# Router batches, a third scatter under way, pair 0's values spread by TensorE, and new instruction orders in a linear-attention and mixture-of-experts kernel

## What was changed

Five batches instead of six; one set of three semaphores for the scatters of the first four batches, so that scatter n waits for scatter n-3, across batches too, and no such wait in the last batch; pair 0's values are replicated by 16 matmuls of PE with a 0/1 matrix (`copiers`, loaded by SP) into banks 6, 4, 5 and 6, and multiplied by DVE in four pieces; pair 1's transposes go to bank 5; the orders of the first four turns are written out on all engines, and the orders of the drain, router and first 24 slots are other ones on all engines.

```
-BATCHES = ((0, 2), (2, 5), (5, 8), (8, 11), (11, 14), (14, 16))
+BATCHES = ((0, 2), (2, 5), (5, 8), (8, 12), (12, 16))
...
-        TURNS = [2] * (len(BATCHES) - 1) + [1]
-        scattered = [[sem(f"scattered{q}_{turn}") for turn in range(TURNS[q])] for q in range(len(BATCHES))]
+        UNDER_WAY = 3
+        PACED = 4 * BATCHES[-2][1]
+        scattered = [sem(f"scattered{turn}") for turn in range(UNDER_WAY)]
+        last_scattered = sem("last_scattered")
...
-                    if g >= TURNS[q] > 1:
-                        pool.wait_ge(scattered[q][g % 2], 16 * (g // 2))
+                    n = 4 * BATCHES[q][0] + g
+                    if n < PACED:
+                        need(pool, scattered[n % UNDER_WAY], 16 * (n // UNDER_WAY))
...
                 if k == 1:
+                    sp.dma_start(copiers, a["con"][:, C_REP:].rearrange("p (v c) -> p v c", v=DV)).then_inc(wo_ld, 16)
                     sp.dma_start(packed[:, wo_at:], a["packed"][:, wo_at:]).then_inc(wo_ld, 16)
...
-                if k >= 2:
+                if k >= 3:
                     replicate_v(k - 2)
...
+            def replicate_v(piece):                 # on PE
+                pe.wait_ge(v_sb, 1)
...
+                for b in range(2):
+                    for j in range(2):
+                        ins = pe.matmul(bank[COPY_BANKS[piece]][b * KD:(b + 1) * KD, j * T:(j + 1) * T],
+                                        copiers[:, 2 * piece + j, :], vt[:, 0, b * T:(b + 1) * T], start=True, stop=True)
+                ins.then_inc(copied, 1)
...
+            def first_keys():                       # on DVE
+                dve.wait_ge(k_done, 1)
+                dve.tensor_scalar(o_rs[:, :], bank[1][:, 0:T], bias[:, B_K:B_K + 1], None, ALU.add).then_inc(multiplied, 1)
+
+            def outer_piece(piece):
...
+                ins = dve.tensor_tensor(kv[:, 0, :].rearrange("p (v t) -> p v t", v=DV)[:, rows, :],
+                                        o_rs[:, :].unsqueeze(1).to_broadcast([P, 2, T]),
+                                        bank[COPY_BANKS[piece]][:, :].rearrange("p (v t) -> p v t", v=2), ALU.mult)
```

More of the change, by code:

```diff
@@ L83, in constants @@
     c[:, C_128:C_128 + NTILE] = P * np.arange(NTILE)[None]
+    col = np.arange(KD)
+    for v in range(DV):
+        c[:, C_REP + v * KD:C_REP + (v + 1) * KD] = (r[:, None] // DV == col[None] // DK) & (r[:, None] % DV == v)
     return c
@@ L1218, in _ @@
             transpose_rows(14)
+            logits(12)
             logits(13)
@@ L1223, in _ @@
             turn(0)
+            turn(1)
             hidden(0)
+            turn(2)
+            hidden(1)
+            back(0)
             prefix(4)
-            turn(1)
-            turn(2)
-            back(0)
-            hidden(1)
+            hidden(2)
             turn(3)
-            prefix(5)
-            hidden(2)
+            turn(4)
             back(1)
-            turn(4)
             hidden(3)
@@ L1337, in evacuate_ht @@
                 need(act, k_done, i - 1)
-                act.activation(ht[:, i % 2, :], bank[0][:, :], ACT.Copy).then_inc(ht_done, 1)
+                act.activation(ht[:, i % 2, :], bank[5 if i == 1 else 0][:, :], ACT.Copy).then_inc(ht_done, 1)
             def evacuate_v(i):
@@ L1425, in _ @@
             take_turned, relu, rstd_out, weigh, expert_step = phase_c_act(act)
-            for k in range(PAIRS):
+            rstd_first(0)
+            copy_wz()
+            rstd_first(1)
+            evacuate_ht(0)
+            evacuate_ht(1)
+            evacuate_v(0)
+            evacuate_v(1)
+            evacuate_q(0)
+            z_abs_of(0)
+            z_exp_of(0)
+            z_log_of(0)
+            sig_exp_of(0)
+            gate_sum(0)
+            rstd_first(2)
+            sig_log_of(0)
@@ L1428, in on @@
+            decay_of(0)
+            z_abs_of(1)
+            evacuate_ht(2)
+            sig_of(0)
+            gate_sum(1)
+            evacuate_q(1)
+            z_exp_of(1)
+            sig_exp_of(1)
+            sig_log_of(1)
+            z_log_of(1)
+            evacuate_v(2)
+            sig_of(1)
+            z_abs_of(2)
+            rstd_first(3)
+            decay_of(1)
+            gate_sum(2)
+            z_exp_of(2)
+            for k in range(4, PAIRS):
                 def on(s):
@@ L1811, in _ @@
             split_bias, slot_table, relu, rows_out, norm_out, expert_step = phase_c_dve(dve)
-            for k in range(PAIRS):
+            stats_first(0)
+            var_first(0)
+            stats_first(1)
+            var_first(1)
+            scale_rest()
+            copy_projections()
+            first_keys()
+            stats_first(2)
+            var_first(2)
+            outer_piece(0)
+            log_sigmoid(0)
+            outer_piece(1)
+            outer_piece(2)
+            outer_piece(3)
+            scan(0)
+            stats_first(3)
+            var_first(3)
+            log_sigmoid(1)
+            copy_ffn()
+            for k in range(4, PAIRS):
                 def on(s):
                     return k >= s
-                if on(0):
-                    stats_first(k)
-                if k == 2:
-                    var_first(k)
+                stats_first(k)
                 if on(5):
                     norm_heads(k - 5)
-                if on(3):
-                    outer_product(k - 3)
+                outer_product(k - 3)
                 if on(5):
                     residual(k - 5)
-                if on(3):
-                    scan(k - 3)
-                if on(2):
-                    log_sigmoid(k - 2)
+                scan(k - 3)
+                log_sigmoid(k - 2)
                 if on(5):
                     stats_second(k - 5)
-                if k != 2:
-                    var_first(k)
-                if k == 0:
-                    copy_projections()
-                if k == 1:
-                    scale_rest()
-                if k == 2:
-                    copy_ffn()
+                var_first(k)
                 if on(5):
@@ L2109, in _ @@
             scatter(0, 3, 4)
+            sum_x(15)
             scatter(0, 4, 5)
@@ L2149, in _ @@
             scatter(3, 11, 12)
+            scatter(3, 12, 13)
+            scatter(3, 13, 14)
+            scatter(3, 14, 15)
+            scatter(3, 15, 16)
             scatter(4, 0, 1)
```

611 lines of the change are left out of this document (317 added, 294 removed).

## The program it belongs to

```
h = ln(x);  q, k, v, g = h@Wq, h@Wk, h@Wv, h@Wg
gk = log_sigmoid(h@gk_w1@gk_w2 + gk_b2) / 16
S_t = exp(gk_t) * S_(t-1) + k_t v_t ;  o_t = q_t S_t        # per head, over the 256 tokens
x1 = x + (rms(o) * silu(g)) @ Wo ;  x1 = x1 + gelu(ln(x1)@W1 + b1)@W2 + b2
x  = layernorm(x + x1)
```

## The kernel as it stood

| what | value |
|---|---|
| median of 3 runs | 471.61 us (470.70 to 471.92) |
| the profiled execution's own time | 472.68 us |
| its span, first to last instruction | 470.9 us |
| mean granted TensorE clock | 0.961 |
| busy: PE, DVE, ACT, POOL | 421.5, 367.0, 341.5, 324.5 us |

### One profiled run, no edit

One profiled execution on the slowest core, in us unless ns is written; L12 is line 12 of the kernel. 1 busy time (PEld: TensorE's weight loads), 2 busy tenths in 40 slices (PEclk: granted clock), 3 DMA queues, 4 the chain that ended last, 5 costly groups with the idle time before them and its releaser, 6 DMA issues. The chain is left out here.

```text
span 470.9 us, 10480 instructions
## 1 busy us (share of the span) xinstructions
PE 421.5 (90%) x2778; PEld 338.9 (72%) x2778; DVE 367.0 (78%) x1207; ACT 341.5 (73%) x976; POOL 324.5 (69%) x298
## 2 busy tenths in 40 slices
PE   5958999999989999899999998489995999999993
PEld 3425666666666666577877878388995999999993
DVE  4378999999989889744887788688774677787874
ACT  2558688888888887697689877575872677777772
POOL 1137699999998999746226665645777877777775
PEclk9979999999999999999998999579998899999998
DMA  6476555656565645070001116346572986677620
GB/s 164 122 180 150 134 135 135 145 146 152 141 153 128 147 118 128 0 222 3 2 13 47 42 47 214 91 121 181 167 231 66 268 239 193 192 200 199 197 68 20
DMA packets 44666, 62.40 MB, mean 133 GB/s; under 512 B 6702, under 2 KB 30129, under 8 KB 42560
## 3 DMA queue, kind: packets, MB, share of 16 engines
q1 hardware_dynamic: 40000, 52.92, 44.1%
q0 software_dynamic: 4320, 8.47, 5.0%
q10 hardware_dynamic: 288, 0.34, 0.3%
HBM read 48.45 MB, written 13.71 MB: 132 GB/s over the span
## 5 line engine op out<-in xcount | busy, mean ns | idle before, releaser
L583 POOL DMA_INDIRECT expert_regions<-row_buffers,row_i x64 | 61.6, 963 | 55.5 <-DMA expert_regions<-row_buffers,row_i 22.4
L928 POOL DMA_INDIRECT out_rows<-h2t x71 | 70.6, 995 | 32.3 <-issue 26.4
L747 PE MATMUL bank<-ew,h2t 128*128 x568 | 80.9, 286 | 4.0 <-DVE h2t L879 3.2
L731 PE MATMUL bank<-h2t,slab 128*128 128x128 f32 x568 | 79.7, 285 | 0.5 <-ACT h2t L765 0.5
L2043 POOL TENSOR_TENSOR states<-states,queries 128x1024 f32<-128x1024 f32 x32 | 75.0, 2365 | 5.0 <-DVE states L1786 5.0
L747 PEld LDWEIGHTS bank<-ew,h2t 128*128 128x128 f32 x568 | 70.4, 195 | 8.4 <-issue 6.4
L1786 DVE TENSOR_TENSOR_SCAN states<-bank,kv 128x512 f32<-128x512 f32 x64 | 72.9, 1203 | 0.5 <-issue 0.4
L731 PEld LDWEIGHTS bank<-h2t,slab 128*128 128x128 f32 x568 | 72.0, 199 | 1.4 <-issue 0.7
L1063 PE MATMUL bank<-states,con 128*128 128x256 f32 x256 | 60.4, 381 | 0.2 <-POOL states L2043 0.2
L1063 PEld LDWEIGHTS bank<-states,con 128*128 128x128 f32 x256 | 47.4, 190 | 7.2 <-POOL states L2043 1.1
L1029 PE MATMUL bank<-ht,wc 128*64 128x256 f32 x320 | 45.2, 412 | 6.0 <-DVE kv L1777 4.5
(11 more groups left out here) (201 smaller groups left out, 881.5 us busy)
## 6 DMA issues: line engine op xcount, KB each, us to landing
slab<-in_slabs SPq DMA_DIRECT2D x71, 258.0 KB
kv<-values_by_head SPq DMA_DIRECT2D x32, 512.0 KB, 6.4
h2t<-expert_regions SPq DMA_DIRECT2D x71, 65.0 KB
x_sb<-in_x SPq DMA_DIRECT2D x32, 128.0 KB, 6.1
values_by_head<-row_buffers SPq DMA_DIRECT2D x16, 256.0 KB, 2.1
out_rows<-h2t POOLq DMA_INDIRECT x71
expert_regions<-row_buffers,row_i POOLq DMA_INDIRECT x64, 2.4
expert_regions<-pad_record SPq DMA_DIRECT2D x9, 65.0 KB, 4.9
```

The costliest lines, as they stand in the source:

```text
L583: pool.indirect_dma_start(out=regions, out_offset=bass.IndirectOffsetOnAxis(ap=row_i[:, q, g:g + 1].bitcast(U32), axis=0), in_=rec[:, ring ...
L731: ins = pe.matmul(to[:, at:at + P], slab[:, item % SLABS_C, c * P:(c + 1) * P], c_xwt[:, s, :], start=True, stop=True)
L747: ins = pe.matmul(bank[7][:, 0:D], c_ht[:, s, c * P:(c + 1) * P], ew2[:, bass.ds(e * HC + c * D, D)], start=(c == 0), stop=(c == HC - 1 an ...
L928: pool.indirect_dma_start(out=out, out_offset=bass.IndirectOffsetOnAxis(ap=rc[:, q, D + 1:REC].bitcast(U32), axis=0), in_=c_y[:, item % RO ...
```

## Forecast, written ahead of the run

PE, busy 421.5 of 470.9 us, was taken as the bound, with holes at the seams waiting for scatters. Terms of -2.5, -1, -4.9 and -7 gave -15.4 us: 456.2 from 471.6, range 448 to 467.

## Measured

The edit saved 3.3% of the run time.

The kernel after took 455.49 us (median of 4 runs, 454.64 to 458.74), the kernel before beside it 471.15 us (469.80 to 471.92): a ratio of 0.967 (95% interval 0.962 to 0.973), 15.7 us less. 456.2 was predicted, with a range of 448 to 467. In a second comparison the ratio was 0.968 (0.964 to 0.971).

The account below looks back on a forecast made before the run.

Parts of the forecast that it names:

- Term 1: The start: PE replicates pair 0's values, so scan(0) starts at 25.8 rather than 28.32; -2.5 us (between 0 and -5).
- the walk: New lists of the start stepped through with the durations of before, giving scan(0) at 25.8 and outer_product(2) at 43.6 to 45.5.
- Term 2: Drain and feed-forward, 185 to 295 us: PE's work the same but for one prefix fewer; -1 us (between +3 and -4.5).
- Term 3: Seam to slot 0: a third scatter removes the hole; -3.9 us, and -1 for the clock (between 0 and -8.5).
- under 5: Sign for the third scatter: landing waits of the scatters under 5 us in all in place of 22.5.
- same 5.2: First slots: holes before back(0), back(1) and back(2) of 2.2, 1.4 and 1.6 us, PE idle 5.2 us as before.
- Term 4: Seam to slot 24: last scatter lands before PE comes; -5.5 us, and -1.5 for the clock (between 0 and -7.6).
- A: Scatters at both seams: the third does nothing, as landings stretch; sum -7, 464.6 us; chance 0.18.
- the rule that they are shared: Scatters at both seams: all issuing engines use the same 16 DMA engines, so a third scatter would stretch the other two.
- C: Slots 0 to 12: PE starts before DVE can feed it and its clock stays low; slower, 478 us; chance 0.05.
- D: Drain: the planned orders make holes of PE of 10 to 15 us, in ones of 0.8; about 470 us; chance 0.06.
- B: First slots and start: PE keeps its full clock and the start wins all; -22, 449.6 us; chance 0.13.

Follow-up runs that it names:

- start_only: The kernel before with only the new start (first four turns, their loads and counts), six batches, two scatters under way; 460.76 us, ratio 0.983.
- sum_early: The kernel after with only sum_x(15) moved on POOL ahead of the first scatter; 450.69 us, ratio 0.962.
- both_early: The kernel after with sum_x(15) ahead of the first scatter and rows_of(6) between parts 0 and 1 of choice_of(1); 450.53 us, ratio 0.961.
- three_only: The kernel before with three scatters under way, counted over the batches, and nothing else of the change; 460.00 us, ratio 0.981.
- two_under_way: The kernel after with two scatters under way in place of three; 463.86 us, ratio 0.989.
- after_again: The kernel after, unchanged, run and traced a second time; 454.15 us, ratio 0.968.
- start_and_three: The kernel before with the new start and three scatters under way, but six batches and old orders behind pair 12; 454.20 us, ratio 0.968.
- dve_moves: both_early with two more DVE moves: rows_of(13) between parts 0 and 1 of choice_of(3), split_bias behind rows_of(2); 451.75 us, ratio 0.962.

## Afterwards

### Why the prediction was right, and where it was not

The total was right (456.2 for 455.5), and so was the sign; two of the four terms were not, and that their errors cancel is luck. By the landmarks of the profiled executions, with the 17 matmuls counted alike: -7.1 for -2.5 in the start, +6.9 for -1 in the drain, -3.4 and -2.5 for -3.9 and -1 at the first seam (hole and clock), -5.5 and -2.2 for -5.5 and -1.5 at slot 24.

**Term 1, the start: -2.5 us predicted, -4.3 at scan(0), -7.1 at first_product(0); outside its bound of -5.** The mechanism held: the values no longer come last, the decay on ACT does:

```profile
18.82 3.70 PE L1060 MATMUL bank<-row_buffers,h2t 128*64 128x256 f32 x32
...
23.25 0.67 ACT L1433 ACTIVATE bank<-z_log,bz 128x510 f32<-128x510 f32 x1
...
24.02 4.57 DVE L1876 TENSOR_TENSOR_SCAN states<-bank,kv 128x512 f32<-128x512 f32 x4 [0.56 <-ACT bank L1433]
```

Three sizes were off. The pieces took 3.70 us, 0.93 each for 0.5: the timeline counts 32 matmuls for the 16 that the code issues, so sixteen rows were eight of these. That was covered, because PE came to them 2.1 us earlier than walked. ACT came to the decay 1.3 us earlier (evacuate_v(1) ends at 19.1, not 20.4) and did nine steps in 4.1 us. So outer_product(1) came at 31.94 (33.7 to 35.0 in the walk) and outer_product(2) at 41.48 (43.6 to 45.5). And the walk left out what the old start's hole cost afterwards. This row of before, and the stretch behind it, were not used:

```profile
28.43 1.12 PE L1029 MATMUL bank<-ht,wc 128*64 128x256 f32 x4 [4.46 <-DVE kv L1777]
```

```profile
27.90:34.80 6.90, 5.68 (x18) 2.52 (x20) 5.61 (x10) 2.60 (x5) 1.93 (x2) 0.51 0.84 190
```

A hole of 4.46 us and 6.9 us of half clock that begin in it; after has a hole of 1.46 at 28.10 and no half clock there. The seams' holes were priced with their clock, the start's was not. The wait for x at 45.29 fell from 1.76 to 0.55 us, as said. About 2 us more came in the turns 2 to 13 (11.1 us a turn for 11.3); with the same start it was 11.2 in start_only, and why is open.

**Term 2, drain and feed-forward: -1 predicted, +7 in the profiled run, about +2.7 in the second trace; the bound was +3.** first_product(0) to the end of the logits took 103.2 us before, 110.1 and 105.9 after. The step that failed is "sum_x(15) now stands behind four scatters ... I cost this at nothing". It was asked who waits for sum_x(15), and that answer was right; it was not asked beside whom it would now run. With `rows_of(6)` behind `choice_of(1, 1)` it made one hole of 3.9 us, where "+3" had thought of three or four of 0.8, and the clock doubled it. sum_early and both_early show it: 100.9 and 102.2 us.

The Trainium skill (SBUF — State Buffer, Who interferes with whom) says that a DVE instruction with two SBUF inputs contends with a GpSimd instruction that reads SBUF, and that one with at most one SBUF input doesn't, outside DVE's 2-port modes. The rows agree on both: L543 and L544 held to within 0.12 us of POOL's end, L478 (bank and SBUF) not held. The page also says that the order of issue decides who blocks. POOL's L2155, which took 2.33 us beside DVE's L819 that began 0.08 us ahead of it, fits that; L543, held by a sum that by the profile began after it, doesn't plainly. Read beside the new lists, the page names the instructions to look for.

**Term 3, the first seam: -3.9 for the hole and -1 for the clock.** turn(0) minus the end of the logits went from 3.9 to 0.5, so the first part is right in size. Its cause is only half right: the third scatter is enough (three_only), but in the new orders it isn't needed. two_under_way has the same 1.1 us there as after_again, as batch 2's scatters begin at 266.92 (before 273.13) and the 32nd starts 4.0 us ahead of the end of the logits (before 1.5). The landing waits fell to 7.1 us where "under 5" was said. The clock's part was too small: the 24 slots take 10.1 us less from turn(0) to slot 24, of which 5.5 is term 4's hole and 1.9 the 17 matmuls that left the stretch. About 2.5 are clock: PE worked 9.29 us at half clock before and 4.33 after, half of which is lost each time, while its idle time outside that hole stayed at 6.2 and 6.1 us. Term 3 had 1 us for it. Its "same 5.2" us of idle PE in the first slots were 3.3 up to 310.5 us.

**Term 4, slot 24: -5.5 for the hole, -1.5 for the clock.** The mechanism held. The last scatter was forecast at 342.7 and started at 342.68; slot 24 could have been turned 5.2 later, at 347.9, and PE came at 351.4: a margin of 3.5 us for 3.2; two_under_way measured 4.2. That these agree so well is luck: batch 3's rows were ready 2.9 us later than forecast (288.55 for 285.7, by the loss of term 2), the scatters and stores behind them took 54.1 us for 57.0, and PE's 351.4 is for a turn that stands 1.9 us of work sooner in its list. In after_again the last scatter starts at 338.22. The clock's part did come and was put too low: slot 24 to the end takes 105.9 and 105.6 us, but the second has 1.9 us more work in it, so 2.2 us went. In the old orders, where the landmark is the same, it is 105.9 us behind the hole of 5.55, 104.8 behind one of 1.99 (start_only), and 102.9 and 103.2 behind none (three_only, start_and_three).

**Rivals.** A (the third scatter does nothing) is refuted by three_only and two_under_way. The landings have a median of 2.3 us (2.3 to 5.8) for 2.4 before (2.3 to 5.0), with a DMA share of 0.61 in 290 to 345 us, so reading the DMA engines as not full decided rightly; the rule that they are shared is not refuted by it. C and D didn't come as priced; but D's mechanism, planned orders that make holes of PE, is what term 2 suffered, at about half of its price at most. B's 449.6 is near what both_early reaches (450.5): the start wins more than 5 and the drain loses nothing. But its other half, PE at full clock through the first slots, isn't there: both_early is at half clock until 5 us behind turn(0).

### What to carry to other kernels

A step that is moved needs two questions: who waits for it, and, between DVE and POOL, which instruction of the other engine will now run beside it. A step that PE waits for goes in front of router-like chains that nobody wants yet, and a hole is priced with the half clock behind it, everywhere and not only where it is longest. When a change of many parts comes out at the forecast, compare landmarks before believing the terms: here -7 and +7 hid each other, and following up the +7 gave another 3 us. A landmark in a list whose order changed must first be checked for the work in front of it: slot 24's moved by 1.9 us of matmuls and hid the clock that term 4 had won.

### What the runs showed of the hardware

- `tensor_tensor` steps of DVE with two SBUF operands and POOL's SBUF sums hold each other up: 0.26 us became 1.97, 1.30, 1.81, 0.67 and 1.31 us (the first and the third of these began 0.58 and 0.41 us ahead of POOL's sum by the profile), each ending 0.1 us after POOL; POOL's 1.27 us became 2.33 when DVE began 0.08 us sooner. A DVE `tensor_tensor` with one operand in a bank kept its 0.69 us. A copy with a single SBUF operand isn't safe for that reason: `split_bias`'s bf16 copy (L825, 128x1024) took 1.64 us beside a sum of POOL in both_early and 0.69 alone in dve_moves.
- The same hole of PE (3.91 and 3.92 us) was followed by 10.2 us at half clock in one execution and 3.4 us in another, one of 2.70 us by 3.4 as well; at the start a hole of 4.46 us came with 6.9 us of half clock (before, 27.9 to 34.8), one of 4.73 with 10.2 (three_only, 27.1 to 37.3). Of the holes of 1.1 us near 240 none was followed by it in both_early, one in rows_early (together with a second of 0.85 us).
- Scatters of 128 rows start every 1.26 us with nothing in the way. Over 64 of them the landing waits are 19 to 22 us with two under way (before, two_under_way, start_only, early_two) and 1.5 to 8 us with three (all others); after's landings took 2.3 us in the median, 5.8 at most.
